# Reordering the work inside the pair loop of a conditioned attention block

**Profile.** One profiled execution on the slowest core, in us unless ns is written; L12 is line 12 of the kernel. 1 busy time (PEld: TensorE's weight loads), 2 busy tenths in 40 slices (PEclk: granted clock), 3 DMA queues, 4 the chain that ended last, 5 costly groups with the idle time before them and its releaser, 6 DMA issues.

```text
span 717.4 us, 11166 instructions; the slowest of 8 cores (715.2 to 717.4 us)
## 1 busy us (share of the span) xinstructions
PE 651.7 (91%) x3970; PEld 531.9 (74%) x3990; DVE 572.0 (80%) x1087; ACT 461.4 (64%) x833; POOL 334.7 (47%) x261
## 2 busy tenths in 40 slices
PE   0899989999887899899999999999999999978997
PEld 0456667776337888788888888888888888866885
DVE  5988889999687567879879879879779778889934
ACT  2966666665775455776776776776866766766421
POOL 1000000000036724967758767758758664579640
PEclk9999999999898999999999999999999999999999
DMA  7991000000020020030030030030030000090003
GB/s 264 287 317 42 1 1 1 2 1 1 0 118 0 1 67 23 1 89 0 1 89 1 1 90 0 1 89 1 1 89 0 1 2 1 18 303 32 1 1 117
DMA packets 30614, 36.91 MB, mean 51 GB/s; under 512 B 1472, under 2 KB 26080, under 8 KB 29280
## 3 DMA queue, kind: packets, MB, share of 16 engines
q1 hardware_dynamic: 29888, 36.18, 17.0%
q10 hardware_dynamic: 672, 0.02, 0.1%
HBM read 32.00 MB, written 4.19 MB: 50 GB/s over the span
## 4 chain that ended last, share of the span: by engine, by line
PE 55%; DVE 26%; ACT 7%; issue 6%; POOL 4%; DMA 1%; SPq 0%; ACTq 0%; DVEq 0%; POOLq 0%
PE banks L1131 19%; PE banks L1313 10%; PE banks L1286 5%; DVE mask L679 5%; DVE prob_sum L879 4%; PE banks L1083 3%; PE banks L1199 3%; DVE half_max L865 3%; PE banks L1201 3%; PE banks L1171 2%; PE banks L1214 2%; PE banks L1219 2%; DVE raw L842 2%; PE banks L1155 2%; DVE tot L712 2%
## 5 line engine op out<-in xcount | busy, mean ns | idle before, releaser
L359 POOL TENSOR_TENSOR prob_low<-prob,prob_high 128x512 fp32r<-128x512 f32 x128 | 184.9, 1445 | 83.7 <-PE banks L1219 63.2
L1131 PE MATMUL banks<-w_high,xh 128*128 128x256 f32 (+1 forms) x512 | 162.1, 317 | 6.5 <-POOL w_low L335 2.6
L1131 PE MATMUL banks<-w_high,xl 128*128 128x256 f32 (+1 forms) x512 | 160.3, 313 | 0.0
L1131 PE MATMUL banks<-w_low,xh 128*128 128x256 f32 (+1 forms) x512 | 159.0, 310 | 0.0
L496 ACT ACTIVATE prob_high<-banks 128x512 fp32r<-128x512 f32 x128 | 76.5, 598 | 92.3 <-PE banks L1201 91.7
L879 DVE TENSOR_TENSOR prob_sum<-prob_sum,prob 128x512 f32<-128x512 f32 x112 | 119.6, 1068 | 9.1 <-ACT prob L501 8.2
L554 ACT ACTIVATE mask<-keys,tests 128x3328 bf16<-128x3328 f32 (+1 forms) x31 | 88.7, 2863 | 45.4 <-DVE tests L718 45.4
L1131 PEld LDWEIGHTS banks<-w_high,xh 128*128 128x128 f32 x512 | 97.6, 191 | 13.1 <-POOL w_low L335 5.3
L865 DVE TENSOR_REDUCE half_max<-banks 128x1 f32<-128x512 f32 x128 | 85.6, 684 | 17.7 <-PE banks L1171 17.2
L1131 PEld LDWEIGHTS banks<-w_high,xl 128*128 128x128 f32 x512 | 97.5, 190 | 2.3
L1131 PEld LDWEIGHTS banks<-w_low,xh 128*128 128x128 f32 x512 | 97.5, 190 | 1.7
(11 more groups left out here) (189 smaller groups left out, 1224.6 us busy)
## 6 DMA issues: line engine op xcount, KB each, us to landing
w_full<-in_L_cond_W_qkv SPq DMA_DIRECT2D x24, 512.0 KB, 8.7
wemb<-in_L_cond_W_emb SPq DMA_DIRECT2D x1, 8192.0 KB, 32.8
x_full<-in_L_cond_W_out SPq DMA_DIRECT2D x8, 512.0 KB, 10.2
x_own<-in_x SPq DMA_DIRECT2D x4, 512.0 KB, 8.7
x_rest<-in_x SPq DMA_DIRECT2D x4, 512.0 KB, 11.7
x_scr<-x_own SPq DMA_DIRECT2D x1, 2048.0 KB, 6.7
residual<-x_scr SPq DMA_DIRECT2D x1, 2048.0 KB, 19.0
out_x<-residual SPq DMA_DIRECT2D x8, 256.0 KB, 3.1
```

The costliest lines, as they stand in the source:

```text
L359: e.tensor_tensor(prob_low[:, w % 2, :], prob[:, w % 2, :], prob_high[:, w % 3, :].bitcast(F32), ALU.subtract).then_inc(t_lo, 1)
L1131: i = e.matmul(proj(t)[:, a0:3 * P], a[:, k, t * P:(t + 1) * P], b[gp % 2][:, k, a0:3 * P], start=(n == 0), stop=(n == TILE_MM - 1), skip_ ...
```

**Old kernel.**

| what | value |
|---|---|
| time, median of 3 runs | 719.07 us (718.98 to 719.67) |
| the profiled execution: time, span of the slowest core | 719.09 us, 717.4 us |
| TensorE (PE) busy | 651.7 us, 91% |
| weight loads (PEld) busy | 531.9 us, 74% |
| VectorE (DVE) busy | 572.0 us, 80% |
| ScalarE (ACT) busy | 461.4 us, 64% |
| GpSimd (POOL) busy | 334.7 us, 47% |
| from 386 to 434 us: PE, DVE, ACT, POOL busy | 46.78, 39.48, 34.26, 34.15 us of 48.00 |

**Reference program.**

```python
# first block: x plus a 0/1 mask of the 10240 largest entries per batch
x = x + topk_mask(diagonal_out(s * cond * softmax(x) / sqrt(n)), k=10240)
# second block (HEADS = 16, d = 64, n = dim = 1024, 4 batches)
scale, shift = split(cond @ W_emb + b_emb, 2)
xn = rms_norm(x, g_norm) * (1.0 + scale) + shift
q, k, v = heads(xn @ W_qkv)
q, k = rms_norm(q, g_q), rms_norm(k, g_k)
attn = softmax(einsum('bhqd,bhkd->bhqk', q, k) * d ** (-0.5))
o = heads_to_rows(einsum('bhqk,bhkd->bhqd', attn, v))
return x + o + o @ W_out
```

**Change tried.** Only the order of instructions and the slots of some tasks change. On VectorE the reads of a PSUM bank that end a pair (`widen`, `share_out`) go ahead of that slot's running sum, the reciprocal (`invert`) goes directly behind it, and the scaling of raw queries and keys (`normal`) goes ahead of the row maxima and of the next tile's squares. The last token tile is read out by ScalarE in slot 8 instead of 9, with its sums and means first in VectorE's slot 9. The means of the first batch (`mean_squares(gp + 2, 0)`) go behind the row maxima of slot 13. The last slice of a pair's weights is split in slot 6 (ScalarE) and 7 (GpSimd) instead of 8. On TensorE, four of the nine projection products of slot 14 go behind the product that makes the maximum row.

```diff
@@ -230,18 +230,18 @@
     STREAM_FROM = 9
     STREAM = [11, 9, 12, 15, 16, 11, 18, 16, 12, 11, 9, 13, 10, 10, 9, 10]
     AHEAD = sum(STREAM[STREAM_FROM:])
-    TILE_OUT = {11: (2, 0), 13: (2, 1), 0: (1, 2), 2: (1, 3), 4: (1, 4), 6: (1, 5), 7: (1, 6), 9: (1, 7)}
+    TILE_OUT = {11: (2, 0), 13: (2, 1), 0: (1, 2), 2: (1, 3), 4: (1, 4), 6: (1, 5), 7: (1, 6), 8: (1, 7)}
     TILE_LOW = {11: (2, 0), 13: (2, 1), 0: (1, 2), 3: (1, 3), 4: (1, 4), 6: (1, 5), 7: (1, 6), 9: (1, 7)}
-    SQUARED = {13: (2, 0), 3: (1, 1), 9: (1, 2)}
     POWER = {14: (2, 0), 3: (1, 1), 9: (1, 2)}
     NORMAL = {15: (2, 0), 4: (1, 1), 10: (1, 2)}
     FEATURES, COPIES, POST = {5: 0, 6: 1, 11: 2}, {7: 0, 10: 1, 12: 2}, {6: 0, 7: 1, 11: 2}
     PEAKS = [(h, c, q) for h, c in ((0, 0), (0, 1), (1, 0), (1, 1)) for q in range(OWN)]
     PEAKS_NEXT = {7: (0,), 8: (1,), 9: (2,), 10: (3,), 12: (4, 5), 13: (6, 7), 14: (8, 9), 15: (10, 11)}
     PEAKS_OWN = {0: (12,), 1: (13,), 2: (14, 15)}
+    TILE_FIRST, HELD = 9, 4
     SUM0, SUM1, WIDEN, SHARE_OUT, ROW0, ROW1, ZERO = 8, 1, 2, 3, 14, 3, 3
-    W_HIGH = {13: (3, 0), 14: (3, 1), 15: (3, 2), 1: (2, 3), 2: (2, 4), 3: (2, 5), 5: (2, 6), 8: (2, 7)}
-    W_LOW = {13: (3, 0), 15: (3, 1), 0: (2, 2), 1: (2, 3), 2: (2, 4), 4: (2, 5), 6: (2, 6), 8: (2, 7)}
+    W_HIGH = {13: (3, 0), 14: (3, 1), 15: (3, 2), 1: (2, 3), 2: (2, 4), 3: (2, 5), 5: (2, 6), 6: (2, 7)}
+    W_LOW = {13: (3, 0), 15: (3, 1), 0: (2, 2), 1: (2, 3), 2: (2, 4), 4: (2, 5), 6: (2, 6), 7: (2, 7)}
     PLAN = {(6, 15): [(q, 0, 2) for q in (0, 1)], (7, 0): [(q, k, 2) for k in (1, 2) for q in (0, 1)],
             (7, 1): [(q, 3, 2) for q in (0, 1)] + [(q, k, 1) for k in (0, 1) for q in (0, 1)],
             (7, 2): [(q, 4, 2) for q in (0, 1)], (7, 3): [(q, k, 2) for k, q in ((0, 2), (0, 3), (1, 2), (1, 3), (2, 2))],
@@ -1019,40 +1019,47 @@
             for gp in range(PAIRS):
                 for s in range(SLOTS):
                     w = SLOTS * gp + s + 1
+                    if gp and s == WIDEN:
+                        widen(gp - 1)
+                    if gp and s == SHARE_OUT:
+                        share_out(gp - 1)
                     if w < SLOTS * PAIRS:
                         prob_add(w)
                     if gp == 0 and s == 1:
                         minus_row(1)
-                    if gp and s == WIDEN:
-                        widen(gp - 1)
-                    if gp and s == SHARE_OUT:
-                        share_out(gp - 1)
+                    if s == SUM0:
+                        invert(gp, 0)
+                    if gp and s == SUM1:
+                        invert(gp - 1, 1)
                     peaks = [(gp, m) for m in PEAKS_OWN.get(s, ())] + [(gp + 1, m) for m in PEAKS_NEXT.get(s, ()) if prepares(gp)]
                     if prepares(gp) and s in POST and POST[s] < 2:
                         post(gp + 1, POST[s])
+                    if s == TILE_FIRST and prepares(gp):
+                        tile_low(gp + 1, T - 1)
+                        mean_squares(gp + 1, 2)
+                    if s in NORMAL and s < SLOTS - 1 and prepares(gp):
+                        normal(gp + 1, NORMAL[s][1])
                     for n, m in peaks[:1]:
                         row_max(n, m)
                     if prepares(gp) and s in POST and POST[s] == 2:
                         post(gp + 1, 2)
-                    if s in TILE_LOW and prepares(gp, TILE_LOW[s][0]):
+                    if s in TILE_LOW and s != TILE_FIRST and prepares(gp, TILE_LOW[s][0]):
                         tile_low(gp + TILE_LOW[s][0], TILE_LOW[s][1])
-                    if s in SQUARED and prepares(gp, SQUARED[s][0]):
-                        mean_squares(gp + SQUARED[s][0], SQUARED[s][1])
+                    if s == 3 and prepares(gp):
+                        mean_squares(gp + 1, 1)
                     if gp == PAIRS - 1:
                         for q in SUMMED.get(s, ()):
                             add_half(q, q, OUT_BANK[q])
-                    if s == SUM0:
-                        invert(gp, 0)
                     if s == SUM0 + 1:
                         add_shares(gp, 0)
                     if gp and s == 0:
                         add_shares(gp - 1, 1)
-                    if gp and s == SUM1:
-                        invert(gp - 1, 1)
                     for n, m in peaks[1:]:
                         row_max(n, m)
-                    if s in NORMAL and prepares(gp, NORMAL[s][0]):
-                        normal(gp + NORMAL[s][0], NORMAL[s][1])
+                    if s == 13 and prepares(gp, 2):
+                        mean_squares(gp + 2, 0)
+                    if s == SLOTS - 1 and prepares(gp, 2):
+                        normal(gp + 2, 0)
                     for k in FINE_HEADS.get((gp, s), ()):
                         heads_fine(k)
                     for k, c in WO_DVE.get((gp, s), ()):
@@ -1398,7 +1405,7 @@
                         stream(gp + 1, done, done + STREAM[s])
                     if s >= STREAM_FROM and prepares(gp, 2):
                         done = sum(STREAM[STREAM_FROM:s])
-                        stream(gp + 2, done, done + STREAM[s])
+                        stream(gp + 2, done, done + STREAM[s] - (HELD if s == ROW0 else 0))
                     if gp == PAIRS - 2 and STREAM_FROM <= s < SLOTS - 1:
                         keep_busy(8)
                     for q, k, part in PLAN.get((gp, s), ()):
@@ -1411,6 +1418,8 @@
                         maximum(n, m)
                     if prepares(gp) and s == ROW0:
                         max_row(gp + 1, 0)
+                        if prepares(gp, 2):
+                            stream(gp + 2, sum(STREAM[STREAM_FROM:s + 1]) - HELD, sum(STREAM[STREAM_FROM:s + 1]))
                     if s == ROW1:
                         max_row(gp, 1)
                     weighed(w)
```

**Estimate beforehand.** TensorE, busy for 91% of the span, was taken to bound the pair loop. Gains of 3.1 + 2.6 + 0.5 + 1.5 = 7.7 us, less about 2 us of new waits, gave 713.5 us, range 706 to 719.5.

**Effect.** The edit saved 1.6% of the run time.

| | before | after |
|---|---|---|
| time, median (runs) | 719.27 us (718.98 to 719.67, 4) | 707.43 us (707.19 to 707.58, 4) |
| ratio, 95% interval | | 0.9835 (0.9818 to 0.9852) |
| profiled execution: time, span of the slowest core | 719.09 us, 717.4 us | 707.19 us, 705.5 us |
| one pair: from VectorE's reciprocal in slot 8 to the next pair's, first to sixth pair | 52.56 to 52.60 us (mean 52.58) | 50.78 to 50.79 us (mean 50.79) |

The change made the kernel 11.8 us faster, 1.65%; 5.6 us were forecast. The time is inside the forecast range, but the gain is more than twice as large.

A forecast was written before the change was run, and what follows sets the result against it.

The forecast's parts named there:

- the maximum row: TensorE's 1.0 us wait in pair_a: scale's update leaves the last maxima's path, four products fill the gap; 0.5 us won.
- the last slice of split weights: TensorE's wait for GpSimd's last w_low: split one slot earlier, so 2.6 us should go.
- the finished heads: TensorE's wait for VectorE's heads_full: no longer behind a 1.36 us running sum, so 3.1 us should go.
- The feared opposite: Running sums behind bank reads delay ScalarE's second exponential and next scores: 0.7 us in seven pairs, 724 us; chance slower 0.12.
- the weight loads: TensorE's loads in under a pair: idle 0.9 us at w_low, 1.0 at raw, 1.1 before scores; gain could be twice 7.7.
- the 2 us taken back: New waits from VectorE's backlog at the pair's start and ScalarE's earlier split in a full stretch: about 2 us lost.
- 1.5 us for scaling raw earlier: VectorE's scaling of raw no longer waits behind a tile's squares: some 0.3 us in each pair, about 1.5 us.

**Why the forecast had the direction right and the size wrong.**

**The main cause.** TensorE sets the pace of the pair loop, and the change removed three stops that it made in nearly every pair: for the last slice of split weights (`w_low`, 0.72 us, six times), for the maximum row (0.43 us, six times) and for the finished heads that hold the shared bank (0.77 us, five times). A pair fell from 52.58 to 50.79 us with the same 50.3 us of undisturbed products in it. From the first pair's reciprocal to the seventh's this makes 10.3 of the 11.9 us by which the span shrank. Tried in parts, the earlier split with the earlier last tile took 4.7 us out of this stretch, the bank reads 3.0 us and the maximum row 2.6 us, together the 10.3 us of the whole.

**Right: the place.** The forecast named the stops on TensorE that the change goes for, and said that the finished heads no longer wait behind a running sum. It held. For the heads the size came out too, but by luck: 3.1 us were forecast and the bank reads alone took 3.0 us out of the loop, yet the five stops were 3.9 us from start to start, and about 1 us came back at the next stop. The feared opposite, running sums that come late and hold up the exponentials, did not show: between 300 and 630 us TensorE has no new stop for scores or probabilities.

**Wrong: the size of two stops.** This is the step that failed. The forecast put the wait for the last slice of split weights at 2.6 us and the maximum row at 0.5 us; the loop gave 4.7 us (with the earlier tile) and 2.6 us. The terms were idle times of TensorE, added up over 330 us of the trace and taken as what can be won. (The stretch left out little: over the whole trace the rows stand at 3.1, 2.6 and 1.1 us.) An idle time is counted from the end of the last product's record, and a record of 512 columns lasts 0.40 us where the next product could start after 0.233 us; the product behind these two stops is late by a further 0.1 us. From start to start the stops were 0.72 us where 0.44 was recorded, 0.77 where 0.61 was, 0.43 where 0.16 was. For the maximum row only half of the record was counted besides, and all of the stop went. The forecast had a sign of this: the weight loads stood idle longer at these places (0.9 us at the w_low wait where the products show 0.4), and it said that by them the sum could be twice as large, but it added up the smaller figures.

**Too high: the 2 us taken back.** New waits at VectorE's backlog and at ScalarE's fuller slots were to cost 2 us. The only stop that grew is at the transposes of raw in slot 5, from 0.33 to 0.53 us in five pairs, 1.0 us in all. It waits for VectorE, and the bank reads alone bring it, so it is already inside their 3.0 us; after the change the trace shows TensorE waiting for nothing but raw between 300 and 630 us, so ScalarE's fuller slots cost nothing there. The bank reads cost the sums almost nothing: before, a sum that ran beside a GpSimd subtraction took 1.35 us and the heads came behind it; after, the heads (0.68 us) run beside the subtraction and the sum behind them takes 0.80 us.

**Wrong: 1.5 us for scaling raw earlier.** With this scaling put back behind the next tile's squares in slot 4 the kernel took 707.63 us against 707.43 us, and a pair was 50.79 us in both. Both inputs of the scaling lie in SBUF, and in both orders it ended 0.55 us after the GpSimd subtraction beside it. This error and the 2 us taken back, which are not lost beyond what the parts measured, partly hid each other: 5.7 us forecast, 2.1 us more for each of the two stops, 1.5 us less for the scaling and 2 us more come to 10.4 us, where the loop gave 10.3.

**Incomplete: the split of the last weights.** The forecast gave it 2.6 us by itself. Moved alone it gave nothing (719.60 us, ratio 1.0001): TensorE came 0.7 us sooner to the transposes of raw in slot 10 and stood there 0.80 us instead of 0.10. Only with the last tile read out a slot earlier, so that its squares, its power and its scaling come earlier too, did the kernel fall to 714.53 us.

**Not in the forecast: the seventh pair.** TensorE's stop at the transposes of raw in slot 10 of the seventh pair, where no products of a later pair stand in between, fell from 2.73 to 1.75 us; with the split and the earlier tile alone it is 1.75 us as well. It lies behind the stretch of the 10.3 us: from the seventh pair's reciprocal to the eighth's the slowest core took 54.76 us before and 53.36 us after, and what follows took 0.8 us longer, for which no cause was sought.

**Open.** Moved alone, the part on the maximum row left the time where it was (719.41 us), because the last pair of the slowest core took 57.7 us instead of 54.8 with a second half-clock stretch in it; taking it out of the finished kernel cost 2.3 us. Why the stretch comes with it alone was not separated. It is not tied to this part: with the split and the earlier tile, two of eight cores had such a second stretch too (last pair 55.4 and 55.5 us, 52.9 on the others), but they were not the slowest.

**What to carry to other kernels.**

Where one engine sets the pace, measure a stop from start to start of its instructions against the undisturbed distance, in one whole period, and multiply by the number of periods; the idle record was too small here, where the records of TensorE overlap. Before a wait is priced, look at the next wait on the same engine: if what releases that one comes no earlier, the time only moves there, so the two are to be moved together. On VectorE, put a read of a PSUM bank that someone waits for in the time in which an operation with two SBUF inputs would stand behind GpSimd anyway.

**What the runs showed of the hardware.**

**VectorE behind GpSimd.** A 128x512 operation of VectorE with both inputs in SBUF, begun while the GpSimd subtraction of the probabilities runs, ends 0.55 us after the subtraction: in the kernel before, 37 of 39 such running sums (the other two 0.57 and 0.62 us) and all 15 such scalings of raw. VectorE's rows before, and GpSimd's beside them:

```profile
449.69 1.35 DVE L879 TENSOR_TENSOR prob_sum<-prob_sum,prob 128x512 f32<-128x512 f32 x1
450.97 0.67 DVE L904 TENSOR_TENSOR heads_full<-head_out,banks 128x512 f32<-128x512 f32 x1
```

```profile
449.21 1.28 POOL L359 TENSOR_TENSOR prob_low<-prob,prob_high 128x512 fp32r<-128x512 f32 x1
```

And after the change:

```profile
444.70 0.68 DVE L904 TENSOR_TENSOR heads_full<-head_out,banks 128x512 f32<-128x512 f32 x1
445.29 0.80 DVE L879 TENSOR_TENSOR prob_sum<-prob_sum,prob 128x512 f32<-128x512 f32 x1
```

```profile
444.24 1.30 POOL L359 TENSOR_TENSOR prob_low<-prob,prob_high 128x512 fp32r<-128x512 f32 x1
```

The sum ends at 451.04 us before, 0.55 us after the subtraction's 450.49, and at 446.09 us after, 0.55 us after 445.54. The heads, which read a bank and one SBUF tile, take 0.67 and 0.68 us, without a subtraction beside them and in the middle of one. The Trainium skill says, in "SBUF — State Buffer", section "Who interferes with whom", that a VectorE instruction with two SBUF inputs contends with a GpSimd instruction that reads SBUF, and that one with at most one SBUF input, outside the two-port modes, does not; by that rule the sum is held up by the subtraction and the heads are not, and these traces agree.

**The clock in the last pair.** With the maximum row moved alone, the slowest core stood for a 1.51 us stop and, after one group of transposes, for another of 0.54 us; then its products of 512 columns started 0.43 us apart for some 3.5 us, at a granted clock of 0.53 from 660 to 663 us (the lower level, 1.2 GHz, for nearly all of it), and only then 0.23 us apart again:

```profile
658.92 0.66 PE L1252 MATMUL banks<-identr,head_fine 128*128 128x128 f32 x4 [1.51 <-DVE head_fine L899]
660.12 0.77 PE L1289 MATMUL banks<-xh,heads_high 128*128 128x512 f32 x1 [0.54 <-DVE half_max L866]
...
661.11 0.63 PE L1289 MATMUL banks<-xh,heads_high 128*128 128x512 f32 x1
661.54 0.63 PE L1289 MATMUL banks<-xh,heads_lo 128*128 128x512 f32 x1
```

The Trainium skill, "TensorE: Matmul & The Clock Gate", section "Wait — 56ns, not 53.3ns?", gives 426.7 ns between starts of 512 columns at the lower level, and the trace agrees with 0.43 us; at the upper level it gives 215.7 ns where this trace has 0.233 us, and the measurement decides. The kernel before has the same two stops (1.50 and 0.54 us) on its slowest core and no half-clock stretch behind them, so the stops alone do not tell whether the clock falls; what else does was not tried.
